# Two norms move into their attention's block, and the low parts follow one job behind the sums

## The chip, the cores and the metric

One core of a Trainium2 chip runs the whole program. The metric is the device time of one execution in microseconds (us). The engines are TensorE (PE, its weight loads PEld), VectorE (DVE), ScalarE (ACT), GpSimd (POOL) and SyncE (SP), which here issues the DMAs (SPq is its queue).

## The reference, cut to what matters

A small transformer on x of shape (4, 256, 128) with a context of (4, 1601, 128): a resampler, a transformer layer with eight experts, six layers as below, and a second mixture of experts. The loop of six layers, each with a self attention, a cross attention to the context and a feed-forward network, is what the change touches most:

```python
for i in range(6):                       # B = 4, 256 tokens, 16 heads of 8
    xn = adaln(x, cond, n1_w[i], n1_b[i])          # layer norm, scaled and shifted by cond
    q, k, v = split(xn @ qkv_w[i].T); q, k = rope(q), rope(k)
    x = x + attn(q, k, v) @ so_w[i].T
    xn = adaln(x, cond, n2_w[i], n2_b[i])
    q = rope(xn @ cq_w[i].T)                       # 4 x 256 queries
    k, v = rope(ctx @ ck_w[i].T), ctx @ cv_w[i].T  # 4 x 1601 keys
    x = x + attn(q, k, v) @ co_w[i].T
    xn = adaln(x, cond, n3_w[i], n3_b[i])
    x = x + gelu(xn @ f1_w[i].T + f1_b[i]) @ f2_w[i].T + f2_b[i]
```

The attention in the layer ahead of the first experts has the same form as the self attention, with biases and without rope.

## The kernel before

The program is a row of blocks. In a block each engine has its own program, run in order, and the engines meet only through semaphores. `clear()` ends each block with a barrier of all engines that also zeroes the semaphores.

`norm_turned` is one such block. For each of the four batches (two tiles of 128 tokens) TensorE turns the attention's output and projects it (only when `project` is given), VectorE adds it to `z_sb` and takes mean and variance (L343 to L350), POOL makes 1/sqrt (L324, L326), VectorE normalises (L355), TensorE turns the result (L309), and VectorE scales and shifts it into `xnT` (L363). The batches are staggered over a loop of B + 5 steps. The first norm of a layer also has two DMAs for later weights.

`attention` is the next block. It begins with its *jobs*. A job projects up to 512 columns of `xnT` or of the context into queries or keys: TensorE multiplies (L1173), and for rope a second time with swapped weights (L1175); VectorE multiplies with cos and sin (L1314, L1316, "mixA", "mixB"); POOL adds both ("tot", L1346). The float32 result is then split into three bfloat16 parts whose sum is the number: ScalarE writes the high part ("hi", L1230), VectorE the remainder ("rest", L1303), ScalarE the middle part ("mid", L1218), POOL the low part ("lo", L1337), and SyncE stores each part to DRAM (L1068 or L1073). All of these buffers come in threes (`JB = 3`), so hi of job j waits until all stores of job j-3 have landed. The orders written out by hand that matter are:

```python
for j in range(NJ):              # ScalarE
    high(j)
    if j >= 1:
        middle(j - 1)
```

On VectorE job j is: both products, `remainder(j - 1)`, and from job 10 of the cross attention on one pair of maxima. On POOL it is: tot(j), then `last_part(j - 2)`; both remaining low parts come at the end. SyncE stores hi, mid and lo of job after job; when it has done those of job j with j >= needed(0), it issues the loads of the first units (L1052 to L1054, "load(0)", "load(1)", ...). A unit is four heads of one batch, with its operands `kst` and `qst` read back from DRAM.

- Self attention and first attention: 4 jobs (queries and keys of tokens 0 to 511, then of 512 to 1023); needed(0) is 2, and three loads are issued behind the stores of job 2.
- Cross attention: 18 jobs: 2 for queries, 512 columns each, then 16 for keys, 400 or 401 columns each; needed(0) is 6, and two loads are issued behind the stores of job 6. The parts of its keys are stored once each, and repeated by the loads (`CTX_REPEATS`), in both kernels.

Row maxima of the scores come first (`max_pair`, L1100, L1107 on TensorE and L1269, L1282 on VectorE), since the softmax subtracts them. In the cross attention the first maxima of unit 0 stand among the jobs from job 10 on, and the first of them waits for load(0). Then the values are made between further maxima, and the main loop of scores, exponentials (L1254) and products follows.

Of the kernel before, what the change touches and what calls it, by code (L numbers as in the profile page):

```python
# [61 lines left out]
def key_tiles(n):  # L62
    return [(k, min(P, n - k)) for k in range(0, n, P)]

# [37 lines left out]
def build_program(nc, T, out):  # L102
# [160 lines left out]
    def norm_turned(src, affine=None, modulate=None, project=None, loads=()):  # L263

        STAGES = 5
        with nc.Block() as block:  # L270
            @block.sync
            def _(sp):
                for to, frm in loads:
                    sp.dma_start(to, frm).then_inc(loaded, 16)
                wait(sp, loaded, 16 * len(loads))

            @block.tensor
            def _(pe):
                if modulate is not None:
                    w = modulate[0]  # L280
                    pe.matmul(psum[:, 6, 0:B], w[:, 0:P], condT[:, :], start=True, stop=True)
                    pe.matmul(psum[:, 6, B:2 * B], w[:, P:2 * P], condT[:, :], start=True, stop=True).then_inc(mod_made, 1)
                for i in range(B + STAGES):
                    b = i
                    if project is not None and b < B:

                        wait(pe, turned_out, b - 1)
                        for q in range(QT):
                            mm = pe.transpose(psum[:, b % 2, q * P:(q + 1) * P], project[0][:, b, q, :], ident[:, :])
                        mm.then_inc(turned, 1)  # L290
                    b = i - 1
                    if project is not None and 0 <= b < B:
                        pe.wait_ge(turned_out, b + 1)

                        wait(pe, proj_read, b - 1)
                        for q in range(QT):
                            o = psum[:, 2 + b % 2, q * D:(q + 1) * D]
                            at = b * S + q * P
                            mm = pe.matmul(o, project[1][:, at:at + P], project[2], start=True, stop=project[3] is None)
                            if project[3] is not None:  # L300
                                mm = pe.matmul(o, ones_row[0:1, :], project[3], start=False, stop=True)
                        mm.then_inc(proj_made, 1)
                    b = i - 3
                    if 0 <= b < B:

                        pe.wait_ge(norm_done, QT * (b + 1))
                        wait(pe, affine_done, b - 1)
                        for q in range(QT):
                            mm = pe.transpose(psum[:, 4 + b % 2, q * P:(q + 1) * P], xhat[:, QT * b + q, :], ident[:, :])  # L309
                        mm.then_inc(transposed, 1)  # L310

            @block.scalar
            def _(act):
                if project is not None:
                    for b in range(B):
                        act.wait_ge(turned, b + 1)
                        act.activation(project[1][:, b * S:(b + 1) * S], psum[:, b % 2, 0:S], ACT.Copy).then_inc(turned_out, 1)

            @block.gpsimd
            def _(pool):  # L320
                for b in range(B):
                    own = slice(QT * b, QT * (b + 1))
                    pool.wait_ge(aggr_done, QT * (b + 1))
                    pool.tensor_scalar(rstd[:, own], mv[:, own, 1], EPS, None, ALU.add).then_inc(eps_added, 1)  # L324
                    pool.wait_ge(eps_added, b + 1)
                    pool.tensor_tensor(rstd[:, own], rstd[:, own], nhalf[:, own], ALU.pow).then_inc(rstd_done, 1)  # L326

            @block.vector
            def _(dve):
                if modulate is not None:  # L330
                    wb = modulate[1]
                    dve.wait_ge(mod_made, 1)
                    dve.tensor_scalar(scl[:, :], psum[:, 6, 0:B], wb[:, 0:1], 1.0, ALU.add, ALU.add).then_inc(mod_ready, 1)
                    dve.tensor_scalar(bia[:, :], psum[:, 6, B:2 * B], wb[:, 1:2], None, ALU.add).then_inc(mod_ready, 1)
                    dve.wait_ge(mod_ready, 2)
                for i in range(B + STAGES):
                    b = i
                    if b < B:
                        tiles = range(QT * b, QT * (b + 1))
                        if project is not None:  # L340
                            dve.wait_ge(proj_made, b + 1)
                            own = slice(QT * b, QT * (b + 1))
                            dve.tensor_tensor(src[:, own, :], src[:, own, :], psum[:, 2 + b % 2, 0:QT * D].rearrange("p (t d) -> p t d", t=QT),  # L343
                                              ALU.add).then_inc(proj_read, 1)
                            dve.wait_ge(proj_read, b + 1)
                        for t in tiles:
                            dve.bn_stats(stats[:, t, :], src[:, t, :]).then_inc(stat_done, 1)
                        dve.wait_ge(stat_done, QT * (b + 1))
                        for t in tiles:
                            dve.bn_aggr(mv[:, t, :], stats[:, t, :]).then_inc(aggr_done, 1)  # L350
                    b = i - 1
                    if 0 <= b < B:
                        dve.wait_ge(rstd_done, b + 1)
                        for t in range(QT * b, QT * (b + 1)):
                            dve.tensor_scalar(xhat[:, t, :], src[:, t, :], mv[:, t, 0:1], rstd[:, t:t + 1],  # L355
                                              ALU.subtract, ALU.mult).then_inc(norm_done, 1)
                    b = i - 2
                    if 0 <= b < B:
                        s = scl[:, b:b + 1] if modulate is not None else affine[0]
                        o = bia[:, b:b + 1] if modulate is not None else affine[1]  # L360

                        dve.wait_ge(transposed, b + 1)
                        dve.tensor_scalar(xnT[:, b * S:(b + 1) * S], psum[:, 4 + b % 2, 0:S], s, o,  # L363
                                          ALU.mult, ALU.add).then_inc(affine_done, 1)
        clear()

# [573 lines left out]
    def attention(bufs, NK, k_dram, v, o_tok, jobs, vjobs, par, needed):  # L940
# [96 lines left out]
        with nc.Block() as block:  # L1037
            @block.sync
            def _(sp):
                def load(u):  # L1040
# [47 lines left out]
            def _(pe):  # L1088
                def max_pair(u, g):
# [113 lines left out]
            def _(act):  # L1203
                def rows(u):
# [57 lines left out]
            def _(dve):  # L1262
                def max_pair(u, g):
# [68 lines left out]
            def _(pool):  # L1332
                def last_part(j):
# [5 lines left out]
                for j, job in enumerate(jobs):  # L1339
# [311 lines left out]
    with ExitStack() as s2:  # L1651
# [17 lines left out]
        norm_turned(z_sb, affine=(vecs[:, 2:3], vecs[:, 3:4]))  # L1669
        jobs, vjobs = [], []  # L1670
        for c in range(NTOK // 512):
            for w, parts in ((0, PARTS_Q), (1, PARTS_K)):
                cols = slice(c * 512, (c + 1) * 512)
                jobs.append(dict(n=512, w=wqkv[:, w * D:(w + 1) * D], ws=None, bias=bq[:, w:w + 1], rhs=xnT[:, cols], parts=parts,
# [3 lines left out]
        attention(bufs, S, k_first_d, v_self, o_tok, jobs, vjobs, par, needed=self_jobs)  # L1678
        norm_turned(z_sb, affine=(vecs[:, 4:5], vecs[:, 5:6]), project=(o_tok, oTT, wo2[:, :], bor[0:1, :]))
# [10 lines left out]
    with ExitStack() as s2:  # L1690
# [13 lines left out]
        def rope_job(wn, rhs, n, pos, parts, dst):  # L1704
# [3 lines left out]
            return dict(n=n, w=w(wn), ws=w(wn + "s"), rhs=rhs, cos=turn(cos), sin=turn(sin), parts=parts, dst=dst)  # L1708

        with nc.Fori(0, NL) as l:  # L1710

            norm_turned(z_sb, modulate=(w("n1"), w("n1b")),
                        loads=((W[:, WLATE:], T["layers"][l, :, WLATE:]), (brow[0:1, 0:D], T["f2_b"][l])))
# [129 lines left out]
```

## Time and profile before

| | |
|---|---|
| median of 3 runs | 4553.8 us (4538.43 to 4556.23) |
| profiled execution | 4558.77 us |
| its span, first to last instruction | 4557.0 us |
| granted TensorE clock, mean | 0.921 |
| TensorE busy | 3659.8 us (80%) |
| VectorE busy | 3081.5 us (68%) |
| ScalarE busy | 2521.8 us (55%) |
| GpSimd busy | 762.1 us (17%) |

Busy time is the sum of an engine's instructions over the whole span; it says nothing of which engine another waits for in a given stage. A row of a timeline gives the start, the duration, the engine, the line, and in square brackets how long the engine had been idle and what ended it; "x2" is a run of two instructions. The granted clock is a share of full speed: 1.00 is 2.4 GHz, 0.50 is 1.2 GHz.

### The profile page before, as it was taken

Reading aid. Unit: us, or ns where it says so; the run is one execution under the profiler, and the core shown is the slowest. Engines: PE = TensorE matmul, PEld = TensorE weight load, DVE = VectorE, ACT = ScalarE, POOL = GpSimd, SP = SyncE. Lnnn points to the kernel's source line nnn. Section 1 sums busy time; section 2 is a strip of 40 time slices with the busy share of each in tenths; the row PEclk is TensorE's granted clock in tenths of the full one; section 3 lists DMA queues with packets and bytes.
Section 4 is the critical chain, followed back from the end, with each engine's and each line's share of the span. In section 5 each row is a group of like instructions: output and inputs, shape, how many; then the busy total and the mean of one; then the engine's idle time right before and its main releaser. Section 6 shows DMA issues by size and latency. Waiting matters only on the chain. (4 is left out here: it accounts for less than half of the span.)

```text
span 4557.0 us, 87878 instructions
## 1 busy us (share of the span) xinstructions
PE 3659.8 (80%) x33692; PEld 1702.2 (37%) x33692; DVE 3081.5 (68%) x6261; ACT 2521.8 (55%) x3319; POOL 762.1 (17%) x736
## 2 busy tenths in 40 slices
PE   5999999967966886688866887778866888668879
PEld 2555555533623223332233323332232323332236
DVE  4666666654257994689746994689846895579921
ACT  3555555525243773457733774457834776437733
POOL 2434343330013001210013000130013000130000
PEclk9999999978978997899978998899978999789989
DMA  2000000012023221232123220242223221232201
GB/s 56 1 14 5 10 5 1 1 40 89 27 66 82 51 46 52 64 65 47 30 73 81 48 46 24 67 89 46 38 64 76 48 53 26 67 83 50 46 23 31
DMA packets 208528, 208.57 MB, mean 46 GB/s; under 512 B 29438, under 2 KB 179034, under 8 KB 206938
## 3 DMA queue, kind: packets, MB, share of 16 engines
q1 hardware_dynamic: 208090, 202.69, 18.8%
q8 instruction: 280, 4.59, 0.4%
q14 instruction: 158, 1.29, 0.1%
HBM read 137.55 MB, written 64.18 MB: 44 GB/s over the span
## 5 line engine op out<-in xcount | busy, mean ns | idle before, releaser
L1254 ACT ACTIVATE probs<-psum 128x1024 f32<-128x1024 f32 x1472 | 1496.2, 1026 | 377.0 <-PE psum L1130 359.9
L1269 DVE TENSOR_REDUCE mp<-psum 128x1 f32<-128x400 f32 (+1 forms) x3072 | 1601.1, 570 | 125.4 <-PE psum L1100 124.4
L1143 PE MATMUL psum<-probs,v_ctx 128*9 128x256 f32 (+1 forms) x9984 | 773.9, 383 | 0.0
L1100 PE MATMUL psum<-kst,qst 57*128 57x400 bf16 (+1 forms) x3072 | 523.5, 337 | 294.3 <-DVE mp L1269 232.0
L1130 PE MATMUL psum<-qst,kst 57*128 57x256 bf16 (+1 forms) x5888 | 589.8, 279 | 2.2 <-ACT v_ctx L1223 2.2
L812 DVE TENSOR_REDUCE mp<-psum 128x2 f32<-128x928 f32 (+1 forms) x256 | 287.5, 1123 | 304.9 <-PE psum L631 304.3
L324 POOL TENSOR_SCALAR rstd<-mv 128x2 f32<-128x2 f32 x84 | 19.0, 226 | 2650.9 <-DVE mv L350 2650.4
L1130 PEld LDWEIGHTS psum<-qst,kst 57*128 57x128 bf16 (+1 forms) x5888 | 177.0, 96 | 603.5 <-issue 553.0
L1282 DVE TENSOR_REDUCE nm<-psum 128x2 bf16<-128x512 f32 x448 | 289.9, 693 | 163.2 <-PE psum L1107 152.0
L760 ACT ACTIVATE probs<-psum 128x1024 f32<-128x1024 f32 (+1 forms) x256 | 248.3, 970 | 162.3 <-PE psum L657 156.3
L1100 PEld LDWEIGHTS psum<-kst,qst 57*128 57x128 bf16 x3072 | 150.6, 93 | 497.3 <-DVE mp L1269 341.5
L926 POOL TENSOR_TENSOR psumm<-psumm,probs 128x512 f32<-128x512 f32 x192 | 260.0, 1354 | 405.6 <-ACT probs L760 391.5
L1230 ACT ACTIVATE hi_layers<-tot_layers 128x400 bf16<-128x400 f32 (+2 forms) x132 | 74.2, 562 | 377.8 <-POOL tot_layers L1346 179.7
L657 PE MATMUL psum<-qf,kf 64*128 64x256 f32 (+1 forms) x1920 | 252.7, 379 | 0.0
L671 PE MATMUL psum<-probs,vals 128*64 128x256 f32 (+1 forms) x1920 | 250.1, 380 | 0.0
L1143 PEld LDWEIGHTS psum<-probs,v_ctx 128*9 128x9 f32 (+1 forms) x9984 | 149.4, 88 | 256.5 <-ACT probs L1254 141.8
L1107 PE MATMUL psum<-kst,qst 57*128 57x256 bf16 x896 | 104.6, 319 | 150.2 <-DMA qst<-zeros 84.1
L657 PEld LDWEIGHTS psum<-qf,kf 64*128 64x128 f32 (+1 forms) x1920 | 179.4, 184 | 39.3 <-issue 0.2
L1346 POOL TENSOR_TENSOR tot_layers<-mixA_layers,mixB_layers 128x400 f32<-128x400 f32 (+2 forms) x132 | 159.9, 1212 | 192.1 <-DVE mixB_layers L1316 191.7
L1207 ACT ACTIVATE srow<-psum 65x512 bf16<-65x512 f32 x208 | 123.3, 593 | 119.2 <-PE psum L1116 112.4
L1568 ACT ACTIVATE l_moe_h<-psum,l_moe_b 128x512 f32<-128x512 f32 x128 | 88.0, 687 | 169.9 <-PE psum L1510 169.9
L671 PEld LDWEIGHTS psum<-probs,vals 128*64 128x64 f32 (+1 forms) x1920 | 135.8, 137 | 117.0 <-issue 68.1
(199 smaller groups left out, 4661.9 us busy)
## 6 DMA issues: line engine op xcount, KB each, us to landing
kst<-k_ctx_parts SPq DMA_DIRECT2D x192, 200.1 KB
kst<-k_ctx_parts SPq DMA_DIRECT2D x192, 100.1 KB
qst<-q_parts SPq DMA_DIRECT2D x224, 56.0 KB
kst<-k_self_parts SPq DMA_DIRECT2D x192, 56.0 KB
qst<-q_ctx_parts SPq DMA_DIRECT2D x192, 56.0 KB
kst<-k_ctx_parts SPq DMA_DIRECT2D x192, 50.0 KB
l_moe_w<-in_L_w SPq DMA_DIRECT2D x32, 256.0 KB, 2.7
W<-in_layers SPq DMA_DIRECT2D x7, 1155.0 KB
```

The lines of the kernel that those rows point to most:

```text
L657: mm = pe.matmul(psum[0:n, slot + hh, (t % 2) * S:(t % 2 + 1) * S], kf[rows, u % KR, k:k + n], qf[rows, u % QR, :], start=False, stop=(t = ...
L671: mm = pe.matmul(psum[EA * hh:EA * (hh + 1), AB, 0:S], vals[0:n, u // 2 % 2, t, at:at + EA], probs[0:n, g % NP, hh, t % 2, :], start=(t == ...
L760: act.activation(probs[0:n, g % NP, :, 0:len(own), :], psum[0:n, slot:slot + 2, 0:len(own) * S].rearrange("p h (t n) -> p h t n", n=S), AC ...
L812: dve.tensor_reduce(mp[:, w % 2, qt, :, c], psum[:, 4:6, 0:cut[c + 1] - cut[c]], op=ALU.max, axis=AX.X).then_inc(max_read, 1)
L926: pool.tensor_tensor(to, to, probs[0:n, g % NP, 0, 0:len(own), :], ALU.add).then_inc(summed, 1)
L1100: mm = pe.matmul(psum[:, bank(n + hh), 0:cut[c + 1] - cut[c]], qst[rows, r, j, qt * P:(qt + 1) * P], kst[rows, r, j, cut[c]:cut[c + 1]], s ...
L1130: mm = pe.matmul(psum[0:n, slot(("step", s)) + hh, j * S:(j + 1) * S], kst[rows, u % RING, j, k:k + n], qst[rows, u % RING, j, :], start=T ...
L1143: mm = pe.matmul(psum[VW * c:VW * c + VC, AB, 0:S], v[0:n, b, t, 4 * quad + c, :], probs[0:n, m % NP, (2 * hh + j) * S:(2 * hh + j + 1) * ...
L1254: act.activation(probs[0:n, s % NP, :], psum[0:n, slot(("step", s)):slot(("step", s)) + 2, :].rearrange("p a n -> p (a n)"), ACT.Exp, scal ...
L1269: dve.tensor_reduce(mp[:, u % 2, 2 * j + qt, hh, c:c + 1], psum[:, bank(n + hh), 0:cut[c + 1] - cut[c]], op=ALU.max, axis=AX.X).then_inc(m ...
L1282: dve.tensor_reduce(nm[:, u % 2, 2 * j:2 * j + 2, 64 * hh:64 * hh + 1].rearrange("p q h -> p (q h)"), psum[:, bank(n + hh), :].rearrange(" ...
L1346: pool.tensor_tensor(tot[:, j % JB, 0:n], mixA[:, j % JB, 0:n], mixB[:, j % JB, 0:n], ALU.add).then_inc(total_made, 1)
```

## The change

`norm_turned` no longer runs its block. It returns the five engines' programs, with the same instructions, and a wait for batches that are ready. `attention` takes them and runs each at the head of the same engine's program in its own block, so the barrier between norm and jobs is gone, in the first attention and in both attentions of the six layers. The norms ahead of feed-forward and experts run in a block of their own as before (`alone`). A job waits for the batches that its columns need (2 for tokens 0 to 511, 4 for the rest and for the context's keys). On POOL the low part of job j-1, not of j-2, follows the sum of job j.

```diff
+class Programs:
+    def __init__(self, sync, tensor, scalar, gpsimd, vector, made, last):
...
     def norm_turned(src, affine=None, modulate=None, project=None, loads=()):
-        with nc.Block() as block:
...
+        return Programs(sync, tensor, scalar, gpsimd, vector,
+                        made=lambda eng, b: eng.wait_ge(affine_done, b), last=project is not None)
...
-    def attention(bufs, NK, k_dram, v, o_tok, jobs, vjobs, par, needed):
+    def attention(bufs, NK, k_dram, v, o_tok, norm, jobs, vjobs, par, needed):
             def _(sp):
+                norm.sync(sp)
             def _(pe):
+                norm.tensor(pe)
                 for j, job in enumerate(jobs):
                     n, to = job["n"], 2 * (j % 2)
+                    if j == 0 and norm.last:
+                        pe.wait_ge(turned_out, B)
+                        pe.wait_ge(proj_read, B)
+                    norm.made(pe, job["batches"])
                     wait(pe, rotated, 2 * (j - 1))
             def _(act):
+                norm.scalar(act)
             def _(dve):
+                norm.vector(dve)
             def _(pool):
+                norm.gpsimd(pool)
...
                         pool.tensor_tensor(tot[:, j % JB, 0:n], mixA[:, j % JB, 0:n], mixB[:, j % JB, 0:n], ALU.add).then_inc(total_made, 1)
-                    if j >= 2:
-                        last_part(j - 2)
-                for j in range(max(0, NJ - 2), NJ):
-                    last_part(j)
+                    if j >= 1:
+                        last_part(j - 1)
+                last_part(NJ - 1)
...
-                jobs.append(rope_job("q", xnT[:, cols], 512, None, PARTS_Q, ...))
+                jobs.append(rope_job("q", xnT[:, cols], 512, None, PARTS_Q, ..., batches=2 * (c + 1)))
```

## Rows read from the trace of the kernel before

**Rows 1.** Groups by line: busy us, mean ns | idle us before them, what ended it

```profile
L1100 PE MATMUL psum<-kst,qst 57*128 57x400 bf16 (+1 forms) x3072 | 523.5, 337 | 294.3 <-DVE mp L1269 232.0 <-DMA qst<-zeros 59.2 <-ACT v_ctx L1223 2.8
...
L1230 ACT ACTIVATE hi_layers<-tot_layers 128x400 bf16<-128x400 f32 (+2 forms) x132 | 74.2, 562 | 377.8 <-POOL tot_layers L1346 179.7 <-DMA k_ctx_parts<-lo_layers 159.6 <-DMA q_ctx_parts<-lo_layers 33.1
```

**Rows 2.** Timeline across the seam behind the second norm: start us, duration us, engine, line

```profile
1898.84 0.69 PE L309 MATMUL psum<-ident,xhat 128*128 128x128 f32 x2 [0.56 <-DVE xhat L355]
1899.57 0.54 DVE L363 TENSOR_SCALAR xnT<-psum,scl,bia 128x256 f32<-128x256 f32 x1 [0.33 <-PE psum L309]
...
1901.27 2.05 PE L1173 MATMUL psum<-xnT,W 128*128 128x512 f32 x2 [1.74 <-PEq L113]
```

**Rows 3.** Timelines of the self head: POOL, ScalarE, SyncE's queue

```profile
1797.94 1.27 POOL L1346 TENSOR_TENSOR tot_layers<-mixA_layers,mixB_layers 128x512 f32<-128x512 f32 x1 [7.69 <-DVE mixB_layers L1316]
...
1808.68 2.35 POOL L1337 TENSOR_TENSOR lo_layers<-rest_layers,mid_layers 128x512 bf16<-128x512 f32 x2 [0.32 <-ACT mid_layers L1218]
...
1801.58 0.63 ACT L1218 ACTIVATE mid_layers<-rest_layers 128x512 bf16<-128x512 f32 x1
1804.50 0.63 ACT L1230 ACTIVATE hi_layers<-tot_layers 128x512 bf16<-128x512 f32 x1 [2.29 <-POOL tot_layers L1346]
1805.04 0.61 ACT L1218 ACTIVATE mid_layers<-rest_layers 128x512 bf16<-128x512 f32 x1
...
1810.51 0.65 SPq L1052 DMA_DIRECT2D kst<-k_self_parts  x1
```

**Rows 4.** Cross head ahead of the loads: POOL, ScalarE, VectorE, SyncE's queue

```profile
1905.83 1.26 POOL L1346 TENSOR_TENSOR tot_layers<-mixA_layers,mixB_layers 128x512 f32<-128x512 f32 x1 [7.69 <-DVE mixB_layers L1316]
...
1923.48 1.03 POOL L1346 TENSOR_TENSOR tot_layers<-mixA_layers,mixB_layers 128x400 f32<-128x400 f32 x1 [0.24 <-DVE mixB_layers L1316]
...
1925.99 1.03 POOL L1346 TENSOR_TENSOR tot_layers<-mixA_layers,mixB_layers 128x400 f32<-128x400 f32 x1 [0.24 <-DVE mixB_layers L1316]
1926.97 1.28 POOL L1337 TENSOR_TENSOR lo_layers<-rest_layers,mid_layers 128x401 bf16<-128x401 f32 x1
...
1910.51 0.61 ACT L1218 ACTIVATE mid_layers<-rest_layers 128x512 bf16<-128x512 f32 x1
...
1926.12 1.33 DVE L1303 TENSOR_TENSOR rest_layers<-tot_layers,hi_layers 128x400 f32<-128x400 f32 x1 [0.21 <-ACT hi_layers L1230]
...
1928.94 1.34 SPq L1052 DMA_DIRECT2D kst<-k_ctx_parts  x3
```

**Rows 5.** Cross head behind the loads: TensorE, POOL, ScalarE, VectorE

```profile
1937.16 0.51 PE L1100 MATMUL psum<-kst,qst 57*128 57x400 bf16 x2 [9.59 <-DMA qst<-zeros]
1937.61 1.70 PE L1173 MATMUL psum<-ctxT,W 128*128 128x400 f32 x2
...
1944.44 0.94 POOL L1337 TENSOR_TENSOR lo_layers<-rest_layers,mid_layers 128x400 bf16<-128x400 f32 x1 [2.08 <-ACT mid_layers L1218]
1946.56 1.29 POOL L1346 TENSOR_TENSOR tot_layers<-mixA_layers,mixB_layers 128x400 f32<-128x400 f32 x1 [1.17 <-DVE mixB_layers L1316]
...
1959.67 1.03 POOL L1346 TENSOR_TENSOR tot_layers<-mixA_layers,mixB_layers 128x400 f32<-128x400 f32 x1 [0.20 <-DVE mixB_layers L1316]
...
1943.40 0.54 ACT L1230 ACTIVATE hi_layers<-tot_layers 128x401 bf16<-128x401 f32 x1 [11.61 <-DMA k_ctx_parts<-lo_layers]
1943.84 0.52 ACT L1218 ACTIVATE mid_layers<-rest_layers 128x400 bf16<-128x400 f32 x1
...
1947.88 0.54 ACT L1230 ACTIVATE hi_layers<-tot_layers 128x400 bf16<-128x400 f32 x1 [1.83 <-POOL tot_layers L1346]
...
1943.97 0.58 DVE L1303 TENSOR_TENSOR rest_layers<-tot_layers,hi_layers 128x401 f32<-128x401 f32 x1 [2.72 <-ACT hi_layers L1230]
...
1962.30 0.57 DVE L1303 TENSOR_TENSOR rest_layers<-tot_layers,hi_layers 128x400 f32<-128x400 f32 x1 [0.20 <-ACT hi_layers L1230]
```

**Rows 6.** Two stretches: us, busy us (count) of each engine, granted clock, DMA share, GB/s

```profile
1937.00:1941.00 4.00, 3.84 (x9) 1.53 (x10) 1.95 (x4) 0.00 (x0) 0.00 (x0) 0.56 0.96 163
1941.00:1961.00 20.00, 12.31 (x44) 5.45 (x44) 16.69 (x32) 6.75 (x14) 14.35 (x14) 1.00 0.44 113
```

More of the change, by code:

```diff
@@ L269, in norm_turned, with sync, tensor @@
         STAGES = 5
+        def sync(sp):
+            for to, frm in loads:
+                sp.dma_start(to, frm).then_inc(loaded, 16)
+            wait(sp, loaded, 16 * len(loads))
+        def tensor(pe):
+            if modulate is not None:
+                w = modulate[0]
+                pe.matmul(psum[:, 6, 0:B], w[:, 0:P], condT[:, :], start=True, stop=True)
+                pe.matmul(psum[:, 6, B:2 * B], w[:, P:2 * P], condT[:, :], start=True, stop=True).then_inc(mod_made, 1)
+            for i in range(B + STAGES):
+                b = i
+                if project is not None and b < B:
+                    wait(pe, turned_out, b - 1)
+                    for q in range(QT):
+                        mm = pe.transpose(psum[:, b % 2, q * P:(q + 1) * P], project[0][:, b, q, :], ident[:, :])
+                    mm.then_inc(turned, 1)
+                b = i - 1
+                if project is not None and 0 <= b < B:
+                    pe.wait_ge(turned_out, b + 1)
+                    wait(pe, proj_read, b - 1)
+                    for q in range(QT):
+                        o = psum[:, 2 + b % 2, q * D:(q + 1) * D]
+                        at = b * S + q * P
+                        mm = pe.matmul(o, project[1][:, at:at + P], project[2], start=True, stop=project[3] is None)
+                        if project[3] is not None:
+                            mm = pe.matmul(o, ones_row[0:1, :], project[3], start=False, stop=True)
+                    mm.then_inc(proj_made, 1)
+                b = i - 3
+                if 0 <= b < B:
+                    pe.wait_ge(norm_done, QT * (b + 1))
+                    wait(pe, affine_done, b - 1)
+                    for q in range(QT):
+                        mm = pe.transpose(psum[:, 4 + b % 2, q * P:(q + 1) * P], xhat[:, QT * b + q, :], ident[:, :])
+                    mm.then_inc(transposed, 1)
@@ new lines, in scalar, with gpsimd @@
+        def scalar(act):
+            if project is not None:
+                for b in range(B):
+                    act.wait_ge(turned, b + 1)
+                    act.activation(project[1][:, b * S:(b + 1) * S], psum[:, b % 2, 0:S], ACT.Copy).then_inc(turned_out, 1)
+        def gpsimd(pool):
+            for b in range(B):
+                own = slice(QT * b, QT * (b + 1))
+                pool.wait_ge(aggr_done, QT * (b + 1))
+                pool.tensor_scalar(rstd[:, own], mv[:, own, 1], EPS, None, ALU.add).then_inc(eps_added, 1)
+                pool.wait_ge(eps_added, b + 1)
+                pool.tensor_tensor(rstd[:, own], rstd[:, own], nhalf[:, own], ALU.pow).then_inc(rstd_done, 1)
@@ L270, in norm_turned, with alone @@
+        return Programs(sync, tensor, scalar, gpsimd, vector, made=lambda eng, b: eng.wait_ge(affine_done, b), last=project is not None)
+    def alone(norm):
         with nc.Block() as block:
@@ L283, in _ @@
[L283 to L310, printed above, removed]
@@ L328, in _ @@
             @block.vector
             def _(dve):
[L330 to L364, printed above, removed]
@@ L1039, in _ @@
             def _(sp):
+                norm.sync(sp)
                 def load(u):
@@ L1088, in _ @@
             def _(pe):
+                norm.tensor(pe)
                 def max_pair(u, g):
@@ L1203, in _ @@
             def _(act):
+                norm.scalar(act)
                 def rows(u):
@@ L1262, in _ @@
             def _(dve):
+                norm.vector(dve)
                 def max_pair(u, g):
@@ L1332, in _ @@
             def _(pool):
+                norm.gpsimd(pool)
                 def last_part(j):
@@ L1677, in build_program @@
             vjobs.append((xnT, wqkv[:, 2 * D:3 * D], [(b * S + t * P, P) for t in range(KTS_SELF)], v_self[:, b, :, :, 0:HD], bvr[0:1, :]))
-        attention(bufs, S, k_first_d, v_self, o_tok, jobs, vjobs, par, needed=self_jobs)
-        norm_turned(z_sb, affine=(vecs[:, 4:5], vecs[:, 5:6]), project=(o_tok, oTT, wo2[:, :], bor[0:1, :]))
+        attention(bufs, S, k_first_d, v_self, o_tok, norm, jobs, vjobs, par, needed=self_jobs)
+        alone(norm_turned(z_sb, affine=(vecs[:, 4:5], vecs[:, 5:6]), project=(o_tok, oTT, wo2[:, :], bor[0:1, :])))
     ctxT = sb(st, "ctxT", [P, B * SC])
@@ L1736, in build_program @@
                                   v_ctx[0:tiles[lo_][1], b, lo_:hi_, :, 0:HD], None))
-            attention(bufs, SC, k_ctx_d, v_ctx, o_tok, jobs, vjobs, par, needed=lambda u: NTOK // 512 + 4 * (u // QUADS + 1))
-            norm_turned(z_sb, modulate=(w("n3"), w("n3b")), project=(o_tok, oTT, w("co"), None))
+            attention(bufs, SC, k_ctx_d, v_ctx, o_tok, norm, jobs, vjobs, par, needed=lambda u: NTOK // 512 + 4 * (u // QUADS + 1))
+            alone(norm_turned(z_sb, modulate=(w("n3"), w("n3b")), project=(o_tok, oTT, w("co"), None)))
             hid = probs[:, 0:FC, :]
```

76 lines of the change are left out of this document (48 added, 28 removed).

## The prediction, made before the changed kernel had run

> **What bounds the kernel now.** The page's busy shares name no single engine (TensorE 80%, VectorE 68%, ScalarE 55%), so I went to the order of time. Three views carry the argument, read in this order: the groups of instructions by line, for waits around the split of queries and keys; the timeline of each engine over the heads of the second layer's two attentions (a head is the stretch from the norm to the first scores); and the same timeline on both sides of the norm's barrier. The chain of waits ends in the last mixture of experts, which the change leaves alone, so it was no help.
>
> In the groups, high parts (L1230) waited 159.6 + 33.1 us for a store of low parts to land, and only 179.7 us for sums. The first max matmuls waited 59.2 us for a load that ends with the zero rows, about 9.9 us in each of six layers [rows 1]. So in a cross head two things count: how soon SyncE gets to load(0), and how fast the chain of jobs runs. Per job the chain is: VectorE's two products, POOL's sum (tot), ScalarE's high part (hi), VectorE's remainder (rest), ScalarE's middle (mid), POOL's low part (lo), then the stores.
>
> I count from the first tot of the cross head, at 1905.83. Load(0) is issued at 1928.94, which is 23.1 later, behind the stores of job 6. TensorE gets its operands at 1937.16, after 9.59 us of waiting. High part 10 runs at 1943.40, when the stores of job 7, queued behind two loads, have landed. The 18th tot starts at 1959.67 [rows 4, 5]. Value and max matmuls follow, TensorE and VectorE passing them to each other with hardly a pause, so a late start there is not made up.
>
> **Part 1: the norm inside the block.** The last scaled batch (L363) ends at 1900.11 and the first job's matmul starts at 1901.27. TensorE's last transposes end at 1898.84 + 0.69 = 1899.53 [rows 2]. Job 0 needs batches 0 and 1, long ready. TensorE runs its own program in order, so it can't overtake the last transposes, but it no longer waits for L363 and the barrier: it starts near 1899.6, 1.7 us sooner. VectorE, with one scaled batch and a memset left, is free for the first product (L1314) before those 2.05 us of matmuls are over. Both attentions of a layer have this seam, and the first attention too: 13 seams of -1.7 us. The instructions are the same ones; the first norm's two DMAs are still issued and waited for by SyncE, whose next work is the store of the first high part, after the whole norm and the first tot. The bound from below is 1.16 us, the barrier's own gap; from above 1.74 us, what TensorE waited there.
>
> **Part 2: lo(j-1) in place of lo(j-2).** No arithmetic is added. But POOL now does tot(j), lo(j-1), tot(j+1), and lo(j-1) waits for mid(j-1), which ScalarE does only after hi(j), which waits for tot(j). Before, lo(j-2) needed nothing that was not ready. So a closed loop arises, priced from single steps [rows 3, 4, 5]: tot 1.03; to hi 0.03 (1946.56 + 1.29 to 1947.88); hi to the start of mid 0.44; mid 0.52; to lo 0.08 (1943.84 + 0.52 to 1944.44); lo 0.94; to the next tot nothing. Sum 3.04 us a job. Before, sums follow each other at 2.51 us ahead of the load (1923.48, 1925.99).
>
> Queued behind the waiting lo on POOL is tot(j+1), and for it wait hi, rest and VectorE's reuse of mix buffers. The 192.7 us of waiting for landed stores mostly disappear, since stores leave a job earlier, but they were waits of ScalarE, which had room; the loop puts another in their place.
>
> *Cross head.* Tot 0 and tot 1 stand. Mid 0 starts 1910.51 - 1905.83 = 4.68, ends 5.29; lo 0 (512 wide, 1.17) runs from 5.37 to 6.54; with the 512-wide operands of job 1 the next loop is 1.03 + 0.03 + 0.44 + 0.61 + 0.08 + 1.17 = 3.36, so tot 3 starts at 9.9. Four loops of 3.04 put tot 7 at 22.06 and the end of lo 6 one loop on, 25.1. Before, load(0) came 0.69 after lo 6 ended (1928.25); so now it comes at 25.8: 2.7 us later, although the low part was moved one job forward. Its landing (8.2 us) and hi 10 (14.46 us after it, set by stores behind the loads) follow: hi 10 at 40.3. Before, POOL had tot 11 behind it by then (it stood idle for 2.08 us when lo 9 began at 1944.44); now mid 9 and lo 9 stand ahead of tot 11: tot 11 at 40.3 + 1.98 = 42.3, six loops to tot 17 at 60.5. The last rest, which frees VectorE for the remaining maxima, comes 1.66 later (1.03 + 0.03 + 0.54 + 0.06) at 62.2; before, at 1962.30 - 1905.83 = 56.5. So +5.7 us a layer.
>
> *Self head*, 512 wide, four jobs. The loop is 1.27 + 0.03 + 0.54 + 0.61 + 0.08 + 1.17 = 3.70. Mid 0 ends at 1801.58 + 0.63, so lo 0 runs from 4.35 to 5.52 after the first tot, and lo 2 ends two loops later at 12.9; before, it ended at 11.9 (half of the 2.35 us from 1808.68). SyncE issues load(0) behind that store in both (now 1810.51), and its other gate, job 1's landed stores, gets easier. So +1.0 us [rows 3]. The first attention, with a copy for tot, is taken the same.
>
> Rest is the step with two prices: 1.33 us beside a tot (1926.12), 0.58 while POOL stood idle (1943.97), and then the lo behind it took only 0.94 [rows 4, 5]. The loop leaves POOL idle 1.07 us between tot and lo, and rest starts there, since it waits for the same hi; so I take tot and lo at their short durations. Overlapped they took 1.29 and 1.28, a loop of 3.64: the upper end. The lower end is the old pace, 2.62 in the mean of the last five (1946.56 to 1959.67).
>
> The Trainium skill (SBUF — State Buffer, "Who interferes with whom") says a VectorE instruction with two SBUF inputs and a GpSimd one that reads SBUF shut each other out for a whole instruction; by it the sum would be the one above if rest stays in the gap, and the overlapped one if it does not. The long rests in the rows agree with it.
>
> **The sum.** Per layer -1.7 + 1.0 - 1.7 + 5.7 = +3.3; six layers +19.8; the first attention -0.7; together +19.1. Against the profiled execution's own 4558.8 that is 4578. This execution lies 5.0 over the median of the runs, 4553.8, so in medians the forecast is 4573 us, 0.4% slower. "Same" here is within 0.5% (22.8 us), about what a measurement of this kernel can tell from no change. The mechanism should be plain in the trace even where the time is not.
>
> **Rivals.**
> A. *Faster: the landed stores were the real pace.* If the 192.7 us of waits on them set the chain, and if sums then followed at POOL's own 1.03 + 0.94 = 1.97 us, load(0) would come 7 jobs x 0.5 = 3.5 us sooner plus one job (2.5), and the six jobs behind gain 3 more: 9 us in a layer, with the seams 12.4, 76 in all: about 4478. It would decide only if mid(j-1) were done before tot(j) ends. The rows speak against: ScalarE does mid directly behind hi. A milder form, in which store traffic delayed the loads themselves, gives half of it, near 4515. Chance 0.12.
> B. *No change: only the load is late.* The stores of job 6 come later (+2.7), but behind the load VectorE's own 2.6 us a job stays the pace: per layer -3.4 + 1.0 + 2.7 = +0.3, with the first attention +1, and 4555. It would hold if a step of the loop behind the load were shorter than VectorE's; against it, 3.04 is longer. Chance 0.21.
> C. *Slower: the loop overlaps and the clock falls.* At 3.64 a job costs 0.6 more in ten loops, 6 us a layer, 4609; half of it 4591. Beside this, TensorE was granted 1.2 GHz (0.56) in 1937 to 1941 after ten nearly idle us, and 2.4 GHz (1.00) in 1941 to 1961 at 62% busy [rows 6]; with longer jobs it is busy less. At the low level one 400-wide product took 1.70 us and a max pair 0.51 [rows 5], so a job's two and its pair near 3.6, against a loop of 3.04: over the six last jobs +3.4 us a layer, 4593. Chance 0.22.
> Mine has 0.45, with its own range 4561 to 4585. Faster by over 0.5% (under 4531): 0.10, most of A. Slower (over 4577): nearly all of C and a quarter of mine, 0.33. Same: 0.57. The range is 4542 to 4596: it leaves out most of A and the top of C, 0.2 together.
>
> **What the changed profile would show.** Right: in the cross head ahead of load(0) tot starts 3.0 to 3.1 us apart, each lo waiting for mid about 1 us, hi waiting for tot and no longer for stores; load(0) 25 to 27 us after the first tot; last tot at 59 to 62; 1.6 to 1.8 us cut between L363 and the first job's matmul; rest near 0.6 us. Wrong: tot still 2.5 apart (then A or B), rest at 1.3 us beside a long tot (C), a load that lands in less than 8 us, or a low granted clock in the second stretch of jobs. If load(0) comes sooner than 23 us after the first tot, my loop is not there and the time falls.

## The result, and the profile after

The changed kernel takes 4582.3 us (median of 8 runs, 4568.7 to 4590.6) against 4552.3 us before (8 runs): a ratio of 1.0068, 95% interval 1.0052 to 1.0084, so 31 us slower (24 to 38) where +19 (4573) was forecast. Its profiled execution took 4581.1 us with a span of 4579.3, 22.3 over the span before.

The groups of instructions by line of the changed kernel (busy us, mean ns of one, then the idle us ahead of them and what ended it) answer to [rows 1]. The lines are L1131 for the maxima, L1378 for lo, L1342 for rest, L1267 for hi:

```profile
L1131 PE MATMUL psum<-kst,qst 57*128 57x400 bf16 (+1 forms) x3072 | 526.6, 339 | 315.5 <-DVE mp L1308 252.6 <-DMA qst<-zeros 60.2 <-ACT v_ctx L1260 2.5
...
L1378 POOL TENSOR_TENSOR lo_layers<-rest_layers,mid_layers 128x400 bf16<-128x400 f32 (+2 forms) x132 | 131.8, 1002 | 184.6 <-ACT mid_layers L1255 184.6
...
L1342 DVE TENSOR_TENSOR rest_layers<-tot_layers,hi_layers 128x400 f32<-128x400 f32 (+2 forms) x132 | 87.9, 666 | 148.2 <-ACT hi_layers L1267 148.2
...
L1267 ACT ACTIVATE hi_layers<-tot_layers 128x400 bf16<-128x400 f32 (+2 forms) x132 | 74.3, 563 | 461.7 <-POOL tot_layers L1387 398.9 <-DMA k_ctx_parts<-lo_layers 62.8
```

Hi waited 192.7 us for landed stores before and waits 62.8 now; but for tot it waits 398.9 us in place of 179.7, and POOL's lo, idle for 27.8 us in the kernel before, waits 184.6 us for mid. Rest became short, 666 ns in the mean in place of 913. The waiting has changed its name and grown.

The loop itself, in the timeline of the second layer's cross head (POOL, ScalarE, VectorE), where [rows 4] stood before:

```profile
1921.53 1.03 POOL L1387 TENSOR_TENSOR tot_layers<-mixA_layers,mixB_layers 128x400 f32<-128x400 f32 x1
1923.62 0.94 POOL L1378 TENSOR_TENSOR lo_layers<-rest_layers,mid_layers 128x400 bf16<-128x400 f32 x1 [1.07 <-ACT mid_layers L1255]
1924.53 1.03 POOL L1387 TENSOR_TENSOR tot_layers<-mixA_layers,mixB_layers 128x401 f32<-128x401 f32 x1
...
1922.59 0.54 ACT L1267 ACTIVATE hi_layers<-tot_layers 128x400 bf16<-128x400 f32 x1 [2.04 <-POOL tot_layers L1387]
1923.03 0.52 ACT L1255 ACTIVATE mid_layers<-rest_layers 128x400 bf16<-128x400 f32 x1
...
1923.15 0.57 DVE L1342 TENSOR_TENSOR rest_layers<-tot_layers,hi_layers 128x400 f32<-128x400 f32 x1 [1.46 <-ACT hi_layers L1267]
```

Tot, hi 0.03 us behind it, mid 0.44 behind the start of hi, lo 0.07 behind mid, next tot: 3.00 us, with POOL idle 1.07 us (3.04 was worked out). Rest runs in that gap and takes 0.57 us.

The rest of that head: SyncE's queue with load(0), TensorE, ScalarE, POOL, VectorE, where [rows 5] stood:

```profile
1931.25 1.35 SPq L1081 DMA_DIRECT2D kst<-k_ctx_parts  x3
...
1939.48 0.52 PE L1131 MATMUL psum<-kst,qst 57*128 57x400 bf16 x2 [10.05 <-DMA qst<-zeros]
...
1948.43 1.70 PE L1208 MATMUL psum<-ctxT,W 128*128 128x400 f32 x2
...
1946.29 0.54 ACT L1267 ACTIVATE hi_layers<-tot_layers 128x401 bf16<-128x401 f32 x1 [10.73 <-DMA k_ctx_parts<-lo_layers]
...
1905.42 1.26 POOL L1387 TENSOR_TENSOR tot_layers<-mixA_layers,mixB_layers 128x512 f32<-128x512 f32 x1 [6.67 <-DVE mixB_layers L1355]
...
1947.33 0.94 POOL L1378 TENSOR_TENSOR lo_layers<-rest_layers,mid_layers 128x400 bf16<-128x400 f32 x1 [9.77 <-ACT mid_layers L1255]
1948.23 1.03 POOL L1387 TENSOR_TENSOR tot_layers<-mixA_layers,mixB_layers 128x400 f32<-128x400 f32 x1
...
1966.28 1.03 POOL L1387 TENSOR_TENSOR tot_layers<-mixA_layers,mixB_layers 128x400 f32<-128x400 f32 x1
...
1967.91 0.57 DVE L1342 TENSOR_TENSOR rest_layers<-tot_layers,hi_layers 128x400 f32<-128x400 f32 x1 [1.45 <-ACT hi_layers L1267]
```

Counted from the first tot at 1905.42, load(0) is issued at 25.8, the first maxima start at 34.1, hi 10 at 40.9 (it still waits for stores queued behind the loads), lo 9 stands ahead of tot 11 for 9.77 us, tot 11 starts at 42.8, tot 17 at 60.9, and the last rest at 62.5. TensorE's product at 1948.43 took 1.70 us (the same form took 0.94 at 1945.36 in the kernel before), since the granted clock was low again in the first 10 us of this stretch and not in the next 14:

```profile
1945.00:1955.00 10.00, 7.33 (x16) 2.76 (x16) 7.13 (x15) 2.89 (x6) 5.52 (x6) 0.66 0.33 86
1955.00:1969.00 14.00, 8.13 (x36) 4.24 (x36) 10.52 (x22) 5.51 (x12) 8.63 (x10) 0.96 0.40 103
```

The spacing of tot stayed 3.01 in both: the loop hid it.

The self head of the second layer (POOL, SyncE's queue), where [rows 3] stood: load(0) is issued 13.6 us after the first tot, 12.6 before.

```profile
1792.10 1.27 POOL L1387 TENSOR_TENSOR tot_layers<-mixA_layers,mixB_layers 128x512 f32<-128x512 f32 x1 [4.95 <-DVE mixB_layers L1355]
...
1804.10 2.26 POOL L1378 TENSOR_TENSOR lo_layers<-rest_layers,mid_layers 128x512 bf16<-128x512 f32 x2 [1.26 <-ACT mid_layers L1255]
...
1805.71 0.37 SPq L1081 DMA_DIRECT2D kst<-k_self_parts  x1
```

And the two seams, first the one in front of the self attention, then the one in front of the cross attention (L315 turns, L366 scales, L1208 is the first product, L1353 the first rotation), where [rows 2] stood:

```profile
1787.85 0.69 PE L315 MATMUL psum<-ident,xhat 128*128 128x128 f32 x2 [0.56 <-DVE xhat L358]
...
1788.33 1.91 PE L1208 MATMUL psum<-xnT,W 128*128 128x512 f32 x2
1788.57 0.55 DVE L366 TENSOR_SCALAR xnT<-psum,scl,bia 128x256 f32<-128x256 f32 x1 [0.33 <-PE psum L315]
...
1790.28 0.69 DVE L1353 TENSOR_TENSOR mixA_layers<-psum,cos 128x512 f32<-128x512 f32 x1 [0.84 <-PE psum L1208]
...
1899.45 0.69 PE L315 MATMUL psum<-ident,xhat 128*128 128x128 f32 x2 [0.57 <-DVE xhat L358]
1900.87 2.04 PE L1208 MATMUL psum<-xnT,W 128*128 128x512 f32 x2 [0.73 <-DVE xnT L366]
...
1900.17 0.55 DVE L366 TENSOR_SCALAR xnT<-psum,scl,bia 128x256 f32<-128x256 f32 x1 [0.33 <-PE psum L315]
...
1902.94 0.69 DVE L1353 TENSOR_TENSOR mixA_layers<-psum,cos 128x512 f32<-128x512 f32 x1 [1.90 <-PE psum L1208]
```

The first seam shows the product starting with the last transposes still running. In the second, TensorE waited 0.73 us for the last scaled batch.

For all six layers I read the same points off each timeline; the table has their means in us, counted from the first tot of a head, and "seam" is from the start of the last scaling to the first tot. "Self head" and "first scores, cross" run from the first tot to the start of the first exponential behind it. The table holds the kernels of the experiments too.

| kernel | self seam | self head | cross seam | load(0) | tot 11 | tot 12 | tot 17 | first scores, cross |
|---|---|---|---|---|---|---|---|---|
| before | 6.26 | 28.23 | 6.19 | 23.37 | 36.05 | 41.16 | 54.37 | 79.47 |
| after | 3.93 | 29.20 | 5.19 | 25.32 | 42.04 | 45.05 | 60.10 | 85.32 |
| e1 norms only | 3.80 | 28.13 | 5.20 | 23.56 | 35.99 | 41.68 | 55.01 | 81.09 |
| e2 low only | 6.25 | 29.18 | 6.16 | 25.60 | 42.17 | 45.18 | 60.22 | 85.63 |
| e3 mid first | 3.85 | 26.57 | 5.23 | 20.47 | 32.99 | 38.72 | 50.99 | 74.51 |
| e4 second load late | 3.84 | 29.15 | 5.23 | 25.35 | 37.25 | 40.78 | 56.90 | 81.91 |
| e5 mid first, two behind | 3.81 | 28.36 | 5.13 | 23.28 | 35.73 | 41.10 | 54.21 | 80.14 |
| e6 mid first, load late | 3.77 | 26.57 | 5.21 | 20.68 | 32.53 | 35.11 | 47.72 | 71.76 |
| e7 query batches | 3.83 | 29.23 | 3.76 | 24.94 | 41.57 | 44.58 | 59.62 | 84.91 |
| e8 all four | 3.77 | 26.44 | 4.13 | 20.58 | 32.46 | 35.03 | 47.62 | 71.35 |

### The profile page after: what moved, and what is told of

It is laid out like the page before. It is cut to its first block and busy times, and to the rows that moved or that the text cites. A ratio compares the mean times of both kernels' runs of the same rounds, so it can differ in the third digit from the quotient of the medians.

```text
span 4579.3 us, 87695 instructions
## 1 busy us (share of the span) xinstructions
PE 3663.7 (80%) x33692; PEld 1705.4 (37%) x33692; DVE 3050.5 (67%) x6261; ACT 2521.0 (55%) x3319; POOL 733.1 (16%) x736
## 5 line engine op out<-in xcount | busy, mean ns | idle before, releaser
L1131 PE MATMUL psum<-kst,qst 57*128 57x400 bf16 (+1 forms) x3072 | 526.6, 339 | 315.5 <-DVE mp L1308 252.6
L1131 PEld LDWEIGHTS psum<-kst,qst 57*128 57x128 bf16 x3072 | 150.9, 93 | 519.5 <-DVE mp L1308 362.2
L1267 ACT ACTIVATE hi_layers<-tot_layers 128x400 bf16<-128x400 f32 (+2 forms) x132 | 74.3, 563 | 461.7 <-POOL tot_layers L1387 398.9
L1342 DVE TENSOR_TENSOR rest_layers<-tot_layers,hi_layers 128x400 f32<-128x400 f32 (+2 forms) x132 | 87.9, 666 | 148.2 <-ACT hi_layers L1267 148.2
```

Source lines behind the costliest of these rows:

```text
L1131: mm = pe.matmul(psum[:, bank(n + hh), 0:cut[c + 1] - cut[c]], qst[rows, r, j, qt * P:(qt + 1) * P], kst[rows, r, j, cut[c]:cut[c + 1]], s ...
```

## The experiments

e1 to e4 ran on one chip beside 23 runs of the kernel before, e5 to e8 on another beside 22; each ratio is to the kernel before of its own call.

**e1, the norms alone.** The changed kernel with POOL's old order.

```diff
-                    if j >= 1:
-                        last_part(j - 1)
-                last_part(NJ - 1)
+                    if j >= 2:
+                        last_part(j - 2)
+                for j in range(max(0, NJ - 2), NJ):
+                    last_part(j)
```

> The norms run in the attention's block as in the changed kernel, but the low part follows two jobs behind the sum, as before. Theory (a closed loop tot - hi - mid - lo costs time, the seams save some): sums again 2.4 to 2.5 us apart, the first load of the cross head 23.4 us after the first sum, last sum at 54.4, and only the seams differ from before: 2.3 us saved in front of the self attention, 1.0 us in front of the cross attention, so 6 x 3.4 + 2 = 22 us under the kernel before, ratio 0.995, and 0.988 of the changed kernel. Rival (merging the norms itself disturbs the heads, by code, clock or queue): at or over the kernel before, ratio 1.000 to 1.003.

Measured 4539.6 us, ratio 0.9958 (0.9942 to 0.9975). The heads are those of before up to tot 17 within 0.7 us, the seams 2.5 and 1.0 us shorter. The first scores of the cross attention came 1.6 us later than before, between two single executions. The norms' part saves 19 us; the rival falls.

**e2, the low part alone.** The kernel before with POOL's new order, the reverse of the diff above.

> The kernel before with the low part one job behind the sum and nothing else. Theory of the closed loop: sums 3.01 us apart, first load 2 to 2.5 us later in the cross head, last sum 5.7 us later, first scores of the cross attention 5.9 us later and of the self attention 1.0 us later: 6 x 6.9 + 1 = +42 us, ratio 1.009. Rival (the two parts of the change only cost together, since jobs start while the norm's last batch is scaled): ratio 1.000 to 1.003, sums 2.5 us apart.

Measured 4588.4 us, ratio 1.0084 (1.0062 to 1.0106), +38 us, and in the trace the head of the changed kernel, stage for stage. The low part's place costs by itself, and the two parts add: -0.42% and +0.84% make +0.42%, against +0.68% (0.52 to 0.84) for both, which the intervals (about 0.16, 0.22 and 0.16 either way) can't tell apart.

**e3, the loop opened.** The changed kernel with an exchange on ScalarE.

```diff
                 for j in range(NJ):
-                    high(j)
                     if j >= 1:
                         middle(j - 1)
+                    high(j)
```

> The changed kernel with one exchange on ScalarE: middle(j-1) ahead of high(j). Theory of the closed loop: mid(j-1) no longer waits for the sum of job j, so the low part is ready when that sum ends, and POOL works at its own 2.0 to 2.5 us a job with the stores one job earlier; first load of the cross head 20 to 21 us after the first sum (25.3 in the changed kernel, 23.4 before), last sum near 51, self head 1.5 us shorter than before: about 6 x 8.5 = 50 us under the kernel before, ratio 0.988 to 0.991. Rival (the distance of the low part from the sum itself costs, by POOL and VectorE shutting each other out): sums stay 3.0 us or more apart, with remainders at 1.3 us, ratio 1.002 to 1.008.

Measured 4492.1 us, ratio 0.9872 (0.9849 to 0.9895): 58 us faster than before and some 2% faster than the changed kernel. The timeline of the second layer's cross head (POOL, ScalarE, VectorE):

```profile
1899.86 1.37 POOL L1387 TENSOR_TENSOR tot_layers<-mixA_layers,mixB_layers 128x400 f32<-128x400 f32 x1
1901.20 0.94 POOL L1378 TENSOR_TENSOR lo_layers<-rest_layers,mid_layers 128x401 bf16<-128x401 f32 x1
1902.10 1.36 POOL L1387 TENSOR_TENSOR tot_layers<-mixA_layers,mixB_layers 128x400 f32<-128x400 f32 x1
1903.43 0.93 POOL L1378 TENSOR_TENSOR lo_layers<-rest_layers,mid_layers 128x400 bf16<-128x400 f32 x1
...
1901.27 0.54 ACT L1267 ACTIVATE hi_layers<-tot_layers 128x400 bf16<-128x400 f32 x1 [0.35 <-POOL tot_layers L1387]
1902.60 0.54 ACT L1255 ACTIVATE mid_layers<-rest_layers 128x400 bf16<-128x400 f32 x1 [0.80 <-DVE rest_layers L1342]
...
1901.84 0.73 DVE L1342 TENSOR_TENSOR rest_layers<-tot_layers,hi_layers 128x400 f32<-128x400 f32 x1 [0.53 <-ACT hi_layers L1267]
```

Lo follows tot without a pause, since its mid ends at 1903.14 (1902.60 + 0.54), 0.29 us before that lo starts; a job takes 2.22 to 2.24 us here and POOL is not idle. Load(0) is at 20.5 and the first scores 5 us before those of the kernel before. The loop through hi was the cost, and the distance of lo from tot was not: its rival falls.

**e5, the opened order with the old place of lo.** e3 with the POOL order of e1.

> Norms in the block, middle(j-1) ahead of high(j) on ScalarE, and the low part two jobs behind the sum as in the kernel before. It asks whether the low part's place is worth anything once the loop is open. Theory (the place sets when stores go out, and with them load(0)): load(0) of the cross head at about 23 us after the first sum in place of 20.5, high parts wait for landed stores again, first scores 2.5 to 5 us later than with the low part one job behind: 4510 to 4525, ratio to before 0.991 to 0.994. Rival (the exchange on ScalarE is the whole gain): the same time as with both, ratio 0.987.

Measured 4538.6 us, ratio 0.9981 (0.9969 to 0.9992). I had expected 0.991 to 0.994: the exchange alone is worth nothing here (e1, without it, has 0.9958), less than either theory had it. POOL and VectorE of the cross head:

```profile
1914.50 1.03 POOL L1387 TENSOR_TENSOR tot_layers<-mixA_layers,mixB_layers 128x400 f32<-128x400 f32 x1 [0.24 <-DVE mixB_layers L1355]
1915.49 1.28 POOL L1378 TENSOR_TENSOR lo_layers<-rest_layers,mid_layers 128x400 bf16<-128x400 f32 x1
1917.01 1.03 POOL L1387 TENSOR_TENSOR tot_layers<-mixA_layers,mixB_layers 128x400 f32<-128x400 f32 x1 [0.24 <-DVE mixB_layers L1355]
...
1914.55 1.41 DVE L1342 TENSOR_TENSOR rest_layers<-tot_layers,hi_layers 128x401 f32<-128x401 f32 x1
...
1916.37 0.56 DVE L1355 TENSOR_TENSOR mixB_layers<-psum,sin 128x400 f32<-128x400 f32 x1
```

Tots are 2.51 us apart as in the kernel before. Rest starts 0.05 us after the start of a tot and lasts 1.41 us, into the lo that follows at once; the two rotations come behind it, and the next tot waits for them. In e3 lo and tot keep POOL fuller still, but rest starts in the last 0.3 us of a lo: 0.73 us. So this pace of 2.51 us was set by rest standing behind POOL. It was not ScalarE's order, which e5 changes without moving it, nor the landed stores: hi waits 100.3 us for them in e5 and 191.7 in e1 (the groups of L1267), with tots 2.51 us apart in both. The Trainium skill's rule on the two engines (SBUF — State Buffer, "Who interferes with whom"), that one shuts the other out for its whole instruction, agrees with these rows: rest takes 0.57 us alone, 0.73 when it starts near the end of a lo, 1.41 when it starts with a tot, and the POOL instruction behind it is longer (tot 1.36 in place of 1.03, lo 1.28 in place of 0.94).

The pace is the smaller part of what e3 gains over e5. The first row of each of the two fences is tot 7, 17.6 us after the first tot in e3 and 17.5 in e5. But in e3 lo 6 follows it, and in e5 lo 5: so the stores of job 6, and load(0) behind them, go out a job sooner (20.5 against 22.9 in this layer). The first scores are 5.6 us apart in the mean, where 2.5 to 5 was expected of the low part's place. Only both edits together, low part one job behind and mid first, give the gain: 0.9958, 0.9981, 1.0068 and 0.9872 are the four corners, with neither, with mid first, with the low part, with both, all with the norms in the block (the second was measured on the other chip).

**e4, the second load later.** The changed kernel, load(1) of the cross attention issued behind the stores of job 9.

```diff
-                    while first and j >= needed(first[0]):
+                    while first and j >= needed(first[0]) + (3 * first[0] if long else 0):
```

> The changed kernel with load(1) of the cross attention issued three jobs later, behind the stores of job 9, so that load(0) alone stands in front of the stores of job 7. Theory (high part 10 waits for stores queued behind two loads, 14.5 to 15 us after load(0) is issued): that wait shrinks by about the 4.1 us of issuing load(1) and by what its traffic takes; sum 11 at 37 to 39 us after the first in place of 42.0, first scores 4 us sooner: 4557, ratio to the changed kernel 0.995, to before 1.001. Rival (the wait is for load(0)'s own landing or the traffic of the stores): sum 11 stays at 41 to 42, ratio to before 1.0065.

Measured 4560.3 us, ratio 1.001 (0.9996 to 1.0023). Hi 10 of the second layer's cross head:

```profile
1938.04 0.54 ACT L1267 ACTIVATE hi_layers<-tot_layers 128x401 bf16<-128x401 f32 x1 [4.53 <-DMA k_ctx_parts<-lo_layers]
```

It waits 4.53 us for landed stores in place of 10.73, starting 33.7 us after the first tot in place of 40.9; tot 11 comes at 37.3 in the mean, first scores 3.4 us sooner. The wait behind two loads is shown. A part comes back: the six jobs from tot 11 to tot 17 take 19.6 us in place of 18.1. Load(0) itself lands only 0.5 us sooner (first maxima 33.1 after the first tot, 33.5 with both loads).

**e6, opened loop and later second load.** e3 with e4's edit.

> Norms in the block, middle first, low part one job behind, and load(1) of the cross attention three jobs later. Theory: high part 10 no longer waits behind two loads, but sum 11 follows the landing of load(0) and not that wait; so the 5.3 us between sums 11 and 12 shrink to about 3 and the last sum comes 2 us sooner: 6 x 2 = 12 us under the kernel with load(1) in its old place, ratio to before 0.984 to 0.986. Rival (load(0) lands sooner too, since load(1)'s traffic is out of its way): 4 us a layer, 0.982. Other rival (the pace of the last six jobs, VectorE's 2.41 us, is what counts): no change, 0.987.

Measured 4474.1 us, ratio 0.9837 (0.9818 to 0.9855). Tot 12 follows tot 11 by 2.6 us in place of 5.7, and the last tot comes 3.3 us sooner, more than the 2 expected; the rival of an unchanged pace falls. The rival that load(0) lands 4 us sooner has no support in the trace, where the first maxima start 0.5 us sooner (28.4 us after the first tot in place of 28.8); by time alone the interval holds both its 0.982 and the theory's 0.984.

**e7, query batches.** The changed kernel, and the cross attention's query jobs get the argument that the self attention's have.

```diff
-jobs.append(rope_job("cq", xnT[:, cols], 512, None, CTX_PARTS_Q, lambda ...))
+jobs.append(rope_job("cq", xnT[:, cols], 512, None, CTX_PARTS_Q, lambda ..., batches=2 * (c + 1)))
```

> The changed kernel, but the two query jobs of the cross attention wait for the batches of their own columns (2 and 4) and not for all four. Theory (the first product in front of the cross attention waited 0.73 us for the last scaled batch): TensorE starts right behind its last transposes, the first sum comes 4.4 to 4.6 us after the last scaling starts in place of 5.2: 0.7 us a layer, 4 us in all, ratio to the changed kernel 0.999. Rival (the low granted clock in front of the first products sets it): no change of the 5.2 us.

Measured 4562.0 us, ratio 1.0035 (1.0022 to 1.0049), against 1.0068 (1.0052 to 1.0084) without the edit, measured on the other chip: some 15 us (5 to 25) and not 4. The cross seam shrank from 5.19 to 3.76 us in the mean, twice the 0.73 us that the wait had lasted, which is 8.6 us in six layers. TensorE at that seam, and the last scaling:

```profile
1889.85 0.69 PE L315 MATMUL psum<-ident,xhat 128*128 128x128 f32 x2 [0.81 <-DVE xhat L358]
1890.33 1.91 PE L1208 MATMUL psum<-xnT,W 128*128 128x512 f32 x2
1892.04 1.41 PE L1210 MATMUL psum<-xnT,W 128*128 128x512 f32 x2
1893.28 1.02 PE L1208 MATMUL psum<-xnT,W 128*128 128x512 f32 x2
...
1890.58 0.54 DVE L366 TENSOR_SCALAR xnT<-psum,scl,bia 128x256 f32<-128x256 f32 x1 [0.33 <-PE psum L315]
```

There is no gap ahead of the first product, and the third (1893.28) takes 1.02 us for 512 columns, 2.95 us after the first had started. In the changed kernel the product at 1904.41, 3.54 us after its first, still took 1.92. In this layer the seam is 1.57 us shorter. Of that, 0.95 is the start of the first product, which now lies 0.25 us ahead of the start of the last scaling in place of 0.70 behind it; 0.13 is the first product (1.91 in place of 2.04), and 0.50 the second, which fell into the rise of the clock (1.41 in place of 1.91). So the clock, and not only the wait, was in it; whether that part belongs to the edit is taken up in the last section.

**e8, all four.** e6 with e7's edit.

> Norms in the block, middle first, low part one job behind, load(1) three jobs later, query jobs waiting for their own batches. Theory: the gains add, 4 us under the kernel without the last edit, ratio to before 0.983 to 0.986. Rival: the low clock eats the earlier start, same as without it.

Measured 4468.2 us, ratio 0.9822 (0.98 to 0.9843), slightly better than was expected. The seam is 1.1 us shorter than in e6 and the heads the same; in time its interval overlaps with e6's, so that last edit's gain on top is seen in the trace and not in the runs. It is the fastest version I have: 79 us (1.8%) under the kernel before, on the same norms in the block and the same place of the low parts as the change.

## Why the prediction was right, and where it was not

**The closed loop.** Worked out 3.04 us a job, measured 2.99 to 3.02 from tot 3 on, in every cross head (the one spacing across the wait for stores apart). Undone alone (e1) the loss is gone, done alone (e2) it is all there, opened (e3) it turns into a gain. That rest would fit in POOL's gap was right as well.

**The cross head.** In the layer whose rows I used load(0) was put at 25.8 (measured 25.8), hi 10 at 40.3 (40.9), tot 11 at 42.3 (42.8), tot 17 at 60.5 (60.9), the last rest at 62.2 (62.5). In the mean of six layers load(0) is at 25.3, tot 11 at 42.0 and tot 17 at 60.1; there tot 17 came 5.73 us later than before and the first scores 5.85, where +5.7 was worked out. The wait of hi 10 behind job 7's stores, with two loads queued ahead of them, is confirmed by e4.

**The self head.** +1.0 worked out, +0.97 measured.

**The seams: the step that failed.** "Job 0 needs batches 0 and 1, long ready", and from it "1.7 us sooner" for both attentions of a layer. In the cross attention the query jobs are not given their batches and take the default of all four (`batches=B`); I had read the self attention's line for both, and what the section on the change says of tokens 0 to 511 holds for the self and the first attention alone. That seam gave 1.0 us, less than the bound of 1.16 I had set from below: the product starts 0.15 us after the end of the last scaled batch (1900.17 + 0.55 to 1900.87), and not at once. In front of the self attention the saving was larger than the bound of 1.74 us I had set from above, 2.33, because the first product started 0.2 us before the last transposes' modelled end, and because the second product there already ran faster. The two errors cancel, which is luck: 3.3 us a layer where 3.4 was summed.

**The landed stores.** I had held that their 192.7 us were waits of an engine with room. For most jobs e5 and e3 bear it out: with the low part one job behind and no loop, the stores still made hi wait 70.8 us in e3 (the sum of its group of L1267), and the pace was POOL's. It is not so for every job. In the kernel before, hi 4 waits 2.91 us for a store, and the tots around it are 3.55 us apart in place of 2.51:

```profile
1917.41 1.03 POOL L1346 TENSOR_TENSOR tot_layers<-mixA_layers,mixB_layers 128x400 f32<-128x400 f32 x1 [0.24 <-DVE mixB_layers L1316]
1920.96 1.04 POOL L1346 TENSOR_TENSOR tot_layers<-mixA_layers,mixB_layers 128x401 f32<-128x401 f32 x1 [0.21 <-DVE mixB_layers L1316]
...
1918.77 0.54 ACT L1230 ACTIVATE hi_layers<-tot_layers 128x400 bf16<-128x400 f32 x1 [2.91 <-DMA q_ctx_parts<-lo_layers]
```

That is some 1 us once in each cross head, and behind the load one more spacing of 3.47 us stands beside a wait of 2.19 us for a store. Rival A took the stores for the old pace and fell, though its premise that earlier low parts bring something was sound: 58 us faster in e3, where 76 was its price. Its condition, mid(j-1) done before tot(j) ends, is the one that e3 meets.

**Rivals B and C.** B fell: behind the load tots are 3.01 us apart. Of C, one half came without its price: the granted clock was 0.66 in the first part of the second stretch of jobs, which the prediction had named as a sign of being wrong, and the loop was longer than TensorE's work. The time alone does not tell C from the forecast: 4582 is about as near to C's 4591 and 4593 as to 4573. The trace does: tots are 3.01 us apart and not 3.64, and rest takes 0.57 us and not 1.3.

**The size.** The stages that I can read add up to 3.5 us a layer (-2.5 and -1.2 ahead of the heads, +1.0 and +5.9 in them, +0.3 in the main loops), 21 us, and the two profiled executions differ by 22.3. The medians of eight runs differ by 30.0. The profiled execution before lay 6.4 us over its median and the one after 1.3 under; 4573 was reached by taking off 5.0. So the forecast of +19 came near the traces and fell short of the runs' 31 by 12, and the interval of the runs, 24 to 38, begins 5 above it. Which stage differs between a median run and the profiled one can't be read from one trace of each, and stays open. The time lies in the range, which was 54 us wide, and in the narrower one of the mechanism, 4561 to 4585. Of the prediction's three outcomes it is the one called slower (over 4577), which had 0.33, and not the one held most likely, same, with 0.57: the sign and the mechanism were right, and the size was put too low.

## What to carry to other kernels

When a consumer is moved closer to its producer, write down the cycle on in-order engines: if a step waits for work that another engine's program has put behind something newer, the move closes a loop, and its length is the new pace. Then look whether exchanging two instructions on the other engine opens it, since here the changed kernel is 1.3% faster than the kernel before with that exchange and 0.7% slower without. An idle sum by cause is not a pace: two thirds of 193 us of waiting for stores vanished and the kernel got slower.

## What the runs showed of the hardware that I had not expected

TensorE's granted clock rises at different times behind the same work, and two traces can make that look like an effect of the pause ahead of it. In the changed kernel, with 0.73 us of idle ahead of the first product, the granted clock was still 0.50 in the stretch of 2 us that began 2 us after the first product, and 0.58 in the next:

```profile
1902.90:1904.90 2.00, 2.00 (x4) 0.81 (x3) 0.94 (x2) 0.00 (x0) 0.00 (x0) 0.50 0.00 0
1904.90:1906.90 2.00, 2.00 (x4) 0.80 (x3) 0.98 (x2) 0.18 (x1) 1.26 (x1) 0.58 0.00 0
```

In e7, with no gap between the transposes and the first product, it was 0.90 in the stretch that began 2 us after the first product:

```profile
1892.40:1894.40 2.00, 2.00 (x5) 0.76 (x4) 1.32 (x3) 0.00 (x0) 0.14 (x1) 0.90 0.00 0
```

In e8 there is no gap at this seam either, in the same layer, and the clock is as low as in the changed kernel:

```profile
1877.50:1879.50 2.00, 2.00 (x3) 0.79 (x3) 0.97 (x2) 0.00 (x0) 0.00 (x0) 0.50 0.00 0
1879.50:1881.50 2.00, 2.00 (x4) 0.80 (x3) 0.98 (x2) 0.21 (x1) 1.26 (x1) 0.57 0.00 0
```

0.50 is 1.2 GHz. TensorE was busy throughout in all of these stretches (2.00 of 2.00 us), so the pause of 0.73 us is not what kept the clock low. With the first two products at the low level the seam is 5.25 us in the changed kernel and 4.18 in e8, in five of the six layers of each: the earlier start and the shorter first product give 1.07 us, and that is all of the 1.1 that the edit took off in e8. The further 0.4 of e7's 1.43 is the clock's earlier rise, and no run here shows what decides that.
